# Output bias of a decoder's self-attention added by GpSimd in the last two head groups, and its output tiles spread over six steps

## The chip, the cores and the metric

The program runs on the 8 NeuronCores of one Trainium2 chip. Each core computes one batch element by itself; the cores do not talk to each other. The metric is the device time of one launch in microseconds (us), that of the slowest core.

## What is computed

One post-norm decoder layer on `x` of shape (8, 512, 512), in float32, 16 heads of 32:

```python
x = _layernorm(x + _L0_attn_ref(x, Wq, bq, Wk, bk, Wv, bv, W0, b0))          # self-attention, rotary q and k
x = _layernorm(x + _L0_xattn_ref(x, ctx_1024, ctx_1024, mask, Wq, Wk, Wv, Wo))  # cross-attention, no bias
x = _layernorm(x + _L0_ffn_ref(x, Win, bin_, W1, b1, W2, b2, Wout, bout))    # a small feed-forward
# each attention: softmax(q k^T / sqrt(32)) v over 512 keys, heads concatenated, then out @ W0 + b0
```

`b0`, the output bias of the self-attention, and the residual `x` are both added to the attention's output ahead of the first layer norm. The kernel forms `x + b0` early and adds the product later.

## The kernel before, in words

Five instruction streams are written by hand, one for each engine, and synchronise by semaphores; the order in a stream is the order in which the engine works. SyncE (SP) issues all DMAs, in its own order.

An attention runs in 16 steps (`STEPS`), four for each of four head groups (g = 0 to 3, four heads each; kt = 0 to 3 is the block of 128 keys). In step n TensorE makes four score tiles [128 keys x 512 queries] (L1265), the weighted sum of step n - 1 (L1181) and, in the first ten steps, four score tiles for the row maxima of heads needed six steps later (`max_scores`, L1158), which VectorE reduces (L847). ScalarE turns each score tile into probabilities (L652). The sum of the probabilities over the keys needs sums over four key blocks: GpSimd adds the first two blocks of a group (L473, four adds), adds a third (L480, 4, 3, 2 or 0 heads of the group, by `pool_heads`), VectorE adds the third block of the other heads (`add_third`, L892), and in group 2 the fourth too (`add_fourth`, L902). In step 4g + 5 TensorE reduces these sums (`sum_rest`, L1197). For group 2 this stands in step 13 and waits for `acc_full`, that is for the last of the four `add_fourth`; the instructions behind it in TensorE's stream, the second pair of score tiles of step 13 among them, wait with it. GpSimd's first adds of group 3 wait for these sums.

The product with the output weights is cut into tiles: `out_products(layer, t, (g,))` adds head group g to the output of query tile t, in three matmuls (L1234), and `add_residual(t)` adds two more in the cross-attention. Tiles of groups 0 and 1 fill the steps in which no maxima are left: before, groups 0 in steps 10 and 11 (two tiles each), group 1 in steps 12 to 15 (one tile each). A group's tile waits for `o_split`, which VectorE sets in `low_out` (L907, L910): for group 1 in its step 12.

The bias: SP loads `a_bo` into `o_raw` early (L357) and the rows of `x` into `res` (L371), behind the stacking DMAs that it needs for the first group and ahead of the weight load `raw<-c_wk` (L278), nine more stacking DMAs and the second group's row maxima (L326). VectorE then adds `o_raw` to `res` in its steps 0 to 3 (`between_self`, L1028), one tile of 128 rows in each, behind the step's two reductions. `o_raw` is used again by ScalarE for the first group's weighted sum (`copy_out`, L607), which therefore waits for all four adds. GpSimd splits `c_wk` in its groups 0 and 1 (L433) and does nothing between the groups 2 and 3.

Of the kernel before, what the change touches and what calls it, by code (L numbers as in the profile page):

```python
# [7 lines left out]
F32 = mybir.dt.float32  # L8
# [6 lines left out]
H = 16  # L15
# [3 lines left out]
QT = S // P  # L19
NGRP, NC = 4, 4  # L20
STEPS = NGRP * KT
# [11 lines left out]
FT = M * INNER // P  # L33
ACT_FT = (4, 5)
SELF, CROSS, FFN = 0, 1, 2


RAW = {n: i for i, n in enumerate(("v0", "k1", "ctx", "v1", "o1"))}
# [77 lines left out]
GI, XI = g_uses(), x_uses()  # L116
# [4 lines left out]
def decoder(nc, d):  # L121
    with ExitStack() as ctx:
# [3 lines left out]
        def sem(name):  # L126
            return ctx.enter_context(nc.semaphore(name))
# [6 lines left out]
        w_lo = [sb(f"w_lo{i}", [P, KT, D], F32R) for i in range(3)]  # L134
# [32 lines left out]
        b_inner, pairs = sb("b_inner", [P, FT]), sb("pairs", [P, M])  # L167


        win_hi, win_lo = (w_hi[2][:, i].rearrange("p (k m) -> p k m", k=KT) for i in range(2))  # L170
        wout_hi, wout_lo = w_hi[0][:, 0], w_hi[0][:, 1]
        g_hi, g_lo = w_lo[0][:, 0], w_lo[0][:, 1]
# [15 lines left out]
        x_in, k_raw_in = [sem(f"x_in{k}") for k in range(KT)], [sem(f"k_raw_in{k}") for k in range(KT)]  # L188
        o_raw_in, o0_hi, o0_lo = sem("o_raw_in"), sem("o0_hi"), sem("o0_lo")
        raw_in, q1_raw_in, small_in, bo_in = sem("raw_in"), sem("q1_raw_in"), sem("small_in"), sem("bo_in")  # L190
        q_raw_in = [sem(f"q_raw_in{i}") for i in range(KT)]
        table_in, res_in = [sem(f"table_in{t}") for t in range(KT)], [sem(f"res_in{t}") for t in range(QT)]
        f_in, f_out_in, fcol_in = sem("ffn_raw_in"), sem("ffn_out_bias_in"), sem("ffn_columns_in")
# [75 lines left out]
        def _(sp):  # L269
# [97 lines left out]
            stack_first_keys(SELF, 1)  # L367
            max_rows(SELF, 0)
            stack_queries(SELF, 1, range(1))
            for t in range(QT):  # L370
                sp.dma_start(res[:, t], d["x"][t]).then_inc(res_in[t], 16)  # L371
            load_raw("k1", d["c_wk"])
# [41 lines left out]
        def _(pool):  # L414
# [14 lines left out]
            def split_low(name, first=0, last=KT):  # L429

                for k in range(first, last):
                    pool.wait_ge(raw_hi, 4 * RAW[name] + k + 1)
                    pool.tensor_tensor(w_lo[SLOT[name]][:, k], raw[:, k], w_hi[SLOT[name]][:, k],  # L433
                                       ALU.subtract).then_inc(raw_lo, 1)
# [75 lines left out]
            def between_self(g):  # L510
                if g < 2:
                    split_low("k1", 2 * g, 2 * g + 2)

            attention(SELF, between_self)

# [35 lines left out]
        def _(act):  # L551
# [46 lines left out]
            def copy_out(layer, g):  # L598
                q = NGRP * layer + g
                act.wait_ge(o_full, q + 1)  # L600
                if q:

                    act.wait_ge(o_scaled, q)
                else:

                    act.wait_ge(bias_added, QT)
                act.activation(o_raw[:, :], O_ACC[:, :], ACT.Copy).then_inc(o_copied, 1)  # L607

            def round_out(layer, g):
# [190 lines left out]
        def _(dve):  # L800
# [219 lines left out]
            lead(SELF, lambda s: rotated(UNITS - 1) if s == 0 else None)  # L1020

            def between_self(n):
                if n < QT:

                    dve.wait_ge(res_in[n], 16)
                    if n == 0:
                        dve.wait_ge(bo_in, 16)
                    dve.tensor_tensor(res[:, n], res[:, n], o_raw[:, :], ALU.add).then_inc(bias_added, 1)  # L1028
                if 12 <= n < 12 + KT:
                    split_low("ctx", n - 12, n - 11)  # L1030

            attention(SELF, between_self)
            split_low("v1")
            low_cross(0)
            for t in range(QT):
# [57 lines left out]
        def _(pe):  # L1093
# [124 lines left out]
            def out_products(layer, t, groups):  # L1218

                if groups[0] == 0:  # L1220
                    if t == 0:
                        if layer == SELF:
                            pe.wait_ge(o0_lo, KT)
                        else:
                            weights_ready("o1")
                    if t % 2 == 0:
                        x_pair(("out", layer, t // 2))
                out = X[XI["out", layer, t // 2] % NX][:, 512 * (t % 2):512 * (t % 2) + 512]
                slot, ts = SLOT["o" + str(layer)], slice(P * t, P * t + P)
                for g in groups:  # L1230
                    if t == 0 or groups[0] == 0:
                        pe.wait_ge(o_split, NGRP * layer + g + 1)
                    for n, (o, w) in enumerate(((o_hi, w_hi[slot]), (o_hi, w_lo[slot]), (o_lo, w_hi[slot]))):
                        last = pe.matmul(out, o[:, g, ts], w[:, g, :], start=g == 0 and n == 0,  # L1234
                                         stop=g == NGRP - 1 and n == 2)
                if groups[-1] == NGRP - 1:
                    last.then_inc(out_full, 1)
# [18 lines left out]
            def attention(layer):  # L1256
                for n in range(STEPS):
# [24 lines left out]
                    for j in range(2):  # L1282
                        if s < H and (n or j):
                            max_scores(layer, s, j)
                        elif s >= H and n < STEPS - QT:
                            out_products(layer, 2 * (s - H) + j, (0,))
                        for a in range(1, NGRP):
                            if j == 0 and turn_step(a) == n:
                                turn_max(layer, a)
                    if n >= STEPS - QT:  # L1290
                        t = n - (STEPS - QT)
                        out_products(layer, t, (1,))
                        if layer == CROSS:
                            add_residual(t)
                weighted(layer, STEPS - 1)
                for t in range(QT):
# [164 lines left out]
```

## Time and profile before

| | |
|---|---|
| time before, median of 3 runs | 287.45 us (284.15, 287.45, 289.41) |
| the profiled execution | 285.92 us; span of its slowest core, core 5, 284.1 us |
| spans of the other cores | 276.1 to 282.4 us |
| busy on core 5 | TensorE 86%, VectorE 73%, GpSimd 54%, ScalarE 51% |
| granted TensorE clock, mean | 0.938 on core 5, 0.928 to 0.958 on the others |

The page is of core 5, the slowest. Times in the rows are us from the start of that core's span. A timeline row gives the start, the busy time, engine, line, operation, output and inputs, the count of merged instructions and, in brackets, the idle time before and what ended it.

### The profile page before, as it was taken

What the parts mean: (1) busy time and instruction counts of PE and PEld (TensorE: products, weight loads), DVE (VectorE), ACT (ScalarE), POOL (GpSimd) and SP (SyncE); (2) the same over time, 40 slices, a digit from 0 to 9 for tenths busy, and PEclk for the clock granted to TensorE, in tenths of its full rate; (3) what the DMA queues carried; (4) which work ended last, traced back from release to release, by engine and by line L of the source; (5) the groups of instructions that cost most, each with busy time, mean ns of one, the idle gap of its engine ahead of it and who ended that gap; (6) DMA issues with size and microseconds to landing.
All of it is one profiled execution on the core that took longest, in us unless ns stands there. A gap on an engine that the chain in (4) does not pass through costs nothing.

```text
span 284.1 us, 3505 instructions; the slowest of 8 cores (276.1 to 284.1 us)
## 1 busy us (share of the span) xinstructions
PE 245.7 (86%) x1162; PEld 148.8 (52%) x1162; DVE 207.1 (73%) x259; ACT 145.4 (51%) x269; POOL 153.8 (54%) x158
## 2 busy tenths in 40 slices
PE   5997945996956999989999897999999997997891
PEld 4675823873422443534488775864444453545641
DVE  1488999886599399798569614895779898355862
ACT  3444441306451566687348632347676664824553
POOL 8266676606790159938008601802995992706622
PEclk9996895898695999999999999999999999999997
DMA  5988644999920000400610897957000000000003
GB/s 130 280 242 270 141 95 101 191 234 232 276 72 2 0 2 2 150 0 2 250 46 0 193 256 178 212 129 177 11 0 6 1 2 2 0 0 1 2 1 148
DMA packets 15330, 28.69 MB, mean 101 GB/s; under 512 B 4464, under 2 KB 8816, under 8 KB 14416
## 3 DMA queue, kind: packets, MB, share of 16 engines
q1 hardware_dynamic: 15312, 28.47, 38.2%
q8 instruction: 9, 0.15, 0.2%
q14 instruction: 9, 0.07, 0.1%
HBM read 14.70 MB, written 1.05 MB: 55 GB/s over the span
## 4 chain that ended last, share of the span: by engine, by line
PE 40%; DVE 18%; POOL 16%; issue 10%; DMA 8%; SPq 4%; ACT 3%; POOLq 0%; DVEq 0%
PE g L1141 6%; POOL acc L480 6%; PE x L1158 6%; PE g L1265 5%; PE x L1234 5%; PE o_acc L1181 5%; PE g L1126 5%; POOL acc L473 5%; PE s_acc L1197 4%; DMA prob<-a_wq 3%; DVE res L1028 3%; DVE w_lo L813 2%; DMA prob<-xT 2%; DVE values L827 2%; SPq L310 2%
## 5 line engine op out<-in xcount | busy, mean ns | idle before, releaser
L847 DVE TENSOR_REDUCE neg_max<-x 128x2 f32<-128x1024 f32 x64 | 75.7, 1214 | 25.0 <-PE x L1158 24.8
L652 ACT ACTIVATE prob<-g 128x512 f32<-128x512 f32 x128 | 69.6, 597 | 46.4 <-PE g L1265 45.3
L473 POOL TENSOR_TENSOR acc<-prob 128x512 f32<-128x512 f32 x32 | 42.1, 1346 | 39.5 <-PE s_acc L1197 23.2
L1265 PE MATMUL g<-q_stack,k_stack 98*128 98x512 f32 x128 | 47.9, 448 | 2.7 <-DMA q_stack<-neg_rows 2.2
L1158 PE MATMUL x<-k_stack,q_stack 96*128 96x512 f32 x128 | 41.2, 425 | 8.9 <-DVE neg_max L847 6.9
L1265 PEld LDWEIGHTS g<-q_stack,k_stack 98*128 98x128 f32 x128 | 22.9, 195 | 37.6 <-ACT prob L652 27.6
L1181 PE MATMUL o_acc<-prob,values 128*32 128x512 f32 x256 | 35.8, 633 | 0.3
L1158 PEld LDWEIGHTS x<-k_stack,q_stack 96*128 96x128 f32 x128 | 24.8, 202 | 17.3 <-DVE neg_max L847 9.8
L480 POOL TENSOR_TENSOR acc<-acc,prob 128x512 f32<-128x512 f32 x18 | 25.4, 1443 | 0.0
L1126 PE MATMUL g<-x_hi,w_hi 128*128 128x512 f32 x48 | 21.1, 440 | 4.1 <-ACT prob L580 2.1
L492 POOL TENSOR_TENSOR ln<-bn_mv,eps 128x1 f32<-128x1 f32 x12 | 2.7, 228 | 35.3 <-DVE bn_mv L934 35.3
L1126 PE MATMUL g<-x_hi,w_lo 128*128 128x512 f32 x48 | 20.4, 425 | 0.0
L1141 PE MATMUL g<-w_hi,x_hi 128*128 128x512 f32 x32 | 14.1, 442 | 7.2 <-DVE w_lo L813 6.1
L1126 PE MATMUL g<-x_lo,w_hi 128*128 128x512 f32 x48 | 20.3, 423 | 0.0
L1234 PE MATMUL x<-w_hi,o_hi 128*128 128x512 f32 x32 | 13.4, 418 | 2.7 <-DVE o_lo L910 1.7
L1126 PEld LDWEIGHTS g<-x_hi,w_hi 128*128 128x128 f32 x48 | 10.1, 211 | 8.1 <-DVE x_lo L1001 3.1
L1141 PE MATMUL g<-w_hi,x_lo 128*128 128x512 f32 x32 | 13.4, 418 | 0.0
L1141 PE MATMUL g<-w_lo,x_hi 128*128 128x512 f32 x32 | 13.3, 414 | 0.0
L1234 PE MATMUL x<-w_hi,o_lo 128*128 128x512 f32 x32 | 12.6, 393 | 0.0
L1234 PE MATMUL x<-w_lo,o_hi 128*128 128x512 f32 x32 | 12.5, 391 | 0.0
L1141 PEld LDWEIGHTS g<-w_hi,x_hi 128*128 128x128 f32 x32 | 6.5, 204 | 10.0 <-DVE w_lo L813 7.3
L596 ACT ACTIVATE values<-g 128x512 f32<-128x512 f32 x8 | 4.7, 591 | 13.0 <-PE g L1141 13.0
(169 smaller groups left out, 459.4 us busy)
## 6 DMA issues: line engine op xcount, KB each, us to landing
k_stack<-prob SPq DMA_DIRECT2D x36, 128.0 KB, 2.6
q_stack<-o_hi SPq DMA_DIRECT2D x16, 128.0 KB, 3.2
q_stack<-acc SPq DMA_DIRECT2D x14, 128.0 KB, 2.3
k_stack<-prob SPq DMA_DIRECT2D x6, 256.0 KB, 3.7
prob<-xT SPq DMA_DIRECT2D x4, 256.0 KB, 5.8
acc<-rotary SPq DMA_DIRECT2D x2, 512.0 KB, 8.0
prob<-a_wq SPq DMA_DIRECT2D x4, 256.0 KB, 8.0
res<-rotary SPq DMA_DIRECT2D x2, 512.0 KB, 10.8
```

The lines of the kernel that those rows point to most:

```text
L473: pool.tensor_tensor(acc[:, c], prob[:, slot_of(KT * g), c], prob[:, slot_of(KT * g + 1), c], ALU.add).then_inc(acc_added, 1)
L480: pool.tensor_tensor(acc[:, c], acc[:, c], prob[:, slot_of(KT * g + 2), c], ALU.add).then_inc(acc_added, 1)
L652: act.activation(prob[:, slot_of(n), c], G[i % NG][:, :], ACT.Exp, scale=SCALE).then_inc(g_evac, 1)
L847: dve.reduce_max(neg_max[:, a % 2, col:col + 2], X[n % NX][:, :].rearrange("p (t k) -> p t k", t=2), AX.X, negate=True).then_inc(x_done, 1)
L1028: dve.tensor_tensor(res[:, n], res[:, n], o_raw[:, :], ALU.add).then_inc(bias_added, 1)
L1126: one = pe.matmul(out[:, :], w[:, k, ms], x[:, k, :], start=m == 0, stop=m == 3 * KT - 1)
L1141: one = pe.matmul(out[:, :], x[:, k, ts], w[:, k, :], start=n == 0, stop=n == 3 * KT - 1)
L1158: last = pe.matmul(out[:, 512 * t:512 * t + 512], q_stack[0:96, s, q0:q0 + P], k_stack[0:96, s, :], start=True, stop=True)
L1181: last = pe.matmul(O_ACC[32 * c:32 * c + 32, :], values[:, kt, HD * h:HD * h + HD], prob[:, slot_of(n), c], start=kt == 0, stop=kt == KT - ...
L1197: last = pe.matmul(S_ACC[32 * c:32 * c + 32, :], ones[:, :], src[:, c], start=start, stop=stop, tile_position=(0, 32 * c))
L1234: last = pe.matmul(out, o[:, g, ts], w[:, g, :], start=g == 0 and n == 0, stop=g == NGRP - 1 and n == 2)
L1265: pe.matmul(g_bank(("score", layer, n, c))[:, :], k_stack[0:98, slot, P * kt:P * kt + P], q_stack[0:98, slot, :], start=True, stop=True).t ...
```

## The change

The bias vector is copied by a DMA from `o_raw` into a buffer of its own (`bo_rows`, a part of the weights' low halves that the value products have finished with), and the four adds move to GpSimd: tiles 0 and 1 behind its work for head group 2, tiles 2 and 3 behind that for group 3. ScalarE's `copy_out` waits for the copy instead of the adds. VectorE waits for the adds at the end of the attention. The output tiles of groups 0 and 1 are issued by a table over steps 10 to 15, in both attentions.

```diff
+FILL = {10: ((0, 0),), 11: ((1, 0),), 12: ((2, 0), (3, 0)), 13: ((0, 1),), 14: ((1, 1), (2, 1)), 15: ((3, 1),)}
...
+        bo_rows = w_lo[2][:, 0].bitcast(F32)
...
@@ SP
             stack_queries(SELF, 1, range(1))
+            sp.wait_ge(g_evac, GI["v", SELF, QT - 1] + 1)
+            sp.wait_ge(bo_in, 16)
+            sp.dma_start(bo_rows, o_raw[:, :]).then_inc(bo_kept, 16)
             for t in range(QT):
                 sp.dma_start(res[:, t], d["x"][t]).then_inc(res_in[t], 16)
             load_raw("k1", d["c_wk"])
@@ GpSimd
             def between_self(g):
                 if g < 2:
                     split_low("k1", 2 * g, 2 * g + 2)
+                    return
+                if g == 2:
+                    pool.wait_ge(bo_kept, 16)
+                for t in range(2 * g - 4, 2 * g - 2):
+                    pool.wait_ge(res_in[t], 16)
+                    pool.tensor_tensor(res[:, t], res[:, t], bo_rows, ALU.add).then_inc(bias_added, 1)
@@ ScalarE, copy_out
-                    act.wait_ge(bias_added, QT)
+                    act.wait_ge(bo_kept, 16)
@@ VectorE
             def between_self(n):
-                if n < QT:
-
-                    dve.wait_ge(res_in[n], 16)
-                    if n == 0:
-                        dve.wait_ge(bo_in, 16)
-                    dve.tensor_tensor(res[:, n], res[:, n], o_raw[:, :], ALU.add).then_inc(bias_added, 1)
                 if 12 <= n < 12 + KT:
                     split_low("ctx", n - 12, n - 11)
             attention(SELF, between_self)
+            dve.wait_ge(bias_added, QT)
             split_low("v1")
@@ TensorE, out_products
-                    if t == 0 or groups[0] == 0:
+                    if t == 0:
                         pe.wait_ge(o_split, NGRP * layer + g + 1)
@@ TensorE, attention
-                        elif s >= H and n < STEPS - QT:
-                            out_products(layer, 2 * (s - H) + j, (0,))
                         for a in range(1, NGRP):
                             if j == 0 and turn_step(a) == n:
                                 turn_max(layer, a)
-                    if n >= STEPS - QT:
-                        t = n - (STEPS - QT)
-                        out_products(layer, t, (1,))
-                        if layer == CROSS:
+                    for t, group in FILL.get(n, ()):
+                        out_products(layer, t, (group,))
+                        if layer == CROSS and group:
                             add_residual(t)
```

## Rows read from the trace of the kernel before

**Rows 1.** Spans and mean granted clock of three cores, from the view of all cores

```profile
core 4: 280.1 us, clock 0.946
core 5: 284.1 us, clock 0.938
core 6: 282.4 us, clock 0.928
```

**Rows 2.** The bias adds on core 5, then core 6: duration ns min/median/max, first and last start

```profile
L1028 DVE TENSOR_TENSOR res<-res,o_raw x4: 669/676/7759, 72.7 to 91.8; 128x512 f32<-128x512 f32 x4
L1028 DVE TENSOR_TENSOR res<-res,o_raw x4: 681/872/1419, 71.4 to 83.8; 128x512 f32<-128x512 f32 x4
```

**Rows 3.** Timeline of core 5 around the second bias add: VectorE, then GpSimd, then TensorE

```profile
78.43 7.76 DVE L1028 TENSOR_TENSOR res<-res,o_raw 128x512 f32<-128x512 f32 x1
...
78.19 5.02 POOL L480 TENSOR_TENSOR acc<-acc,prob 128x512 f32<-128x512 f32 x4
83.13 2.51 POOL L433 TENSOR_TENSOR w_lo<-raw,w_hi 128x512 fp32r<-128x512 f32 x2
...
87.88 2.35 PE L1158 MATMUL x<-k_stack,q_stack 96*128 96x512 f32 x4 [6.04 <-DVE neg_max L847]
```

**Rows 4.** Core 6, 66 to 90 us: who waited for whom, us in total, times, longest

```profile
PEld g L1265 <- DMA q_stack<-neg_rows: 2.0, 2, 1.5
ACT w_hi L555 <- DMA raw<-c_wk: 1.9, 1, 1.9
```

**Rows 5.** Core 6: SP's issue of a weight, then TensorE's first score tiles of step 4

```profile
68.66 0.38 SPq L278 DMA_DIRECT2D raw<-c_wk  x1
...
83.06 1.22 PE L1265 MATMUL g<-q_stack,k_stack 98*128 98x512 f32 x2 [0.73 <-DMA q_stack<-neg_rows]
```

**Rows 6.** Core 6 in 2 us: busy time by engine, granted clock, DMA share, GB/s

```profile
78.00:80.00 2.00, 0.53 (x5) 0.19 (x1) 2.00 (x2) 1.57 (x3) 2.00 (x3) 1.00 1.03 258
```

**Rows 7.** Core 6, self-attention, steps 10 to 13: VectorE, then GpSimd, then TensorE

```profile
113.20 5.20 DVE L892 TENSOR_TENSOR acc<-acc,prob 128x512 f32<-128x512 f32 x2
118.99 2.48 DVE L902 TENSOR_TENSOR acc<-acc,prob 128x512 f32<-128x512 f32 x4
...
114.70 2.54 POOL L480 TENSOR_TENSOR acc<-acc,prob 128x512 f32<-128x512 f32 x2
122.86 6.37 POOL L473 TENSOR_TENSOR acc<-prob 128x512 f32<-128x512 f32 x4 [5.61 <-PE s_acc L1197]
...
119.12 0.50 PE L1234 MATMUL x<-w_hi,o_hi 128*128 128x512 f32 x1 [1.00 <-DVE o_lo L907]
121.62 1.07 PE L1197 MATMUL s_acc<-acc,ones 128*32 128x512 f32 x8
```

**Rows 8.** The nearest GpSimd operation to the moved adds: bias of the feed-forward, core 5

```profile
L546 POOL TENSOR_TENSOR res<-res,raw x4: 1275/1283/1293, 262.4 to 266.1; 128x512 f32<-128x512 f32 x4
```

**Rows 9.** Core 6, cross-attention, steps 12 and 13: TensorE, then VectorE

```profile
234.31 0.80 PE L1234 MATMUL x<-w_hi,o_hi 128*128 128x512 f32 x1 [2.17 <-DVE o_lo L910]
...
236.62 1.00 PE L1265 MATMUL g<-q_stack,k_stack 98*128 98x512 f32 x2
...
238.43 1.04 PE L1197 MATMUL s_acc<-acc,ones 128*32 128x512 f32 x8
...
239.97 0.39 PE L1234 MATMUL x<-w_hi,o_hi 128*128 128x512 f32 x1
...
241.13 0.62 PE L1265 MATMUL g<-q_stack,k_stack 98*128 98x512 f32 x2
...
234.18 2.48 DVE L902 TENSOR_TENSOR acc<-acc,prob 128x512 f32<-128x512 f32 x4
```

**Rows 10.** Granted clock (third number from the end) on core 6, then twice on core 5

```profile
234.00:237.40 3.40, 3.08 (x7) 2.15 (x7) 2.94 (x7) 0.12 (x1) 0.00 (x0) 0.50 0.00 0
86.00:89.50 3.50, 1.62 (x3) 0.99 (x4) 3.47 (x7) 0.00 (x0) 0.00 (x0) 0.51 0.02 5
89.50:93.00 3.50, 3.50 (x16) 1.27 (x19) 2.92 (x4) 1.08 (x2) 0.00 (x0) 0.52 0.00 0
```

More of the change, by code:

```diff
@@ L190, in decoder @@
         raw_in, q1_raw_in, small_in, bo_in = sem("raw_in"), sem("q1_raw_in"), sem("small_in"), sem("bo_in")
+        bo_kept = sem("bo_kept")
         q_raw_in = [sem(f"q_raw_in{i}") for i in range(KT)]
```

## The prediction

> **What bounds the kernel now.** I read the view of all cores first. The slowest core ends at 284.1 us, the next at 282.4, a third at 280.1 [rows 1]: whatever helps core 5 alone is worth at most the 1.7 us to core 6. Then the chain of waits of core 5, where one bias add stands with almost 8 us. The rows of that line say why it is only there: on core 5 three of the four adds take about 0.67 us and one takes 7.76, on core 6 none takes more than 1.42 [rows 2], and the other six cores look like core 6. The timeline shows what holds the one: it starts at 78.43, 0.24 us after GpSimd began six operations without a gap, which end at 85.64, and it ends 0.55 us after them; TensorE, which needs the maxima behind it, waits 6.04 us [rows 3]. So an add on VectorE can be held beside a run of GpSimd's adds, and in a bad moment until the run ends; the reductions in the same steps are not held.
>
> So two questions decide: what bounds the first four steps on the cores that had no such stall, and where GpSimd's new adds fall.
>
> *First group, other cores.* On core 6 the waits end with transfers, not with VectorE: ScalarE stands 1.9 us for `raw<-c_wk` and TensorE 2.0 us in all for the second group's row maxima [rows 4]; its step 4 starts at 83.06, released by that transfer [rows 5]. The DMA engines are full at that time (share 1.03 at 258 GB/s) [rows 6]. Cores 0, 2 and 3 show the same two releasers; cores 1, 4 and 7 run there at TensorE's pace.
>
> *Steps 10 to 13.* In the self-attention VectorE's pair of third-block adds takes 5.20 us instead of about 1.3: it starts at 113.20 and stands until GpSimd's run ends at 114.70 + 2.54 = 117.24. This is so on seven of the eight cores. Then `low_out` and the four fourth-block adds follow without a gap and end at 121.47, and TensorE's sums start at 121.62 [rows 7]. TensorE's wait of 1.00 us for the split in step 12 [rows 7] is therefore not the last one: 2.5 us later it comes to the sums, which are ready only just then. In the cross-attention the wait in step 12 is 2.17 us, and the sums start at 238.43 though their input was ready at 234.18 + 2.48 = 236.66 [rows 9].
>
> **The change, part by part.**
>
> *Bias adds leave VectorE.* Core 5 loses its stall and is no longer the slowest; the other cores wait for transfers or TensorE, so 0.67 us less of VectorE in a step is worth nothing there. On the profiled execution: -1.7 us, from core 5 to core 6. `copy_out`'s wait changes its cause but ends nothing: the adds end before it on core 6.
>
> *The copy on SP's queue.* Besides one more issue and a wait for the last value tile, 256 KB more (128 partitions of 2 KB) pass through the full engines ahead of `res`, `raw<-c_wk`, nine stacking transfers and the row maxima. At 258 GB/s [rows 6] that is 1.0 us, and step 4 of core 6 starts that much later; 0 if the copy fits a gap, about 1.7 with an issue of some 0.6 us that nothing hides. I take 1.1, since the engines are full.
>
> *Adds in group 2.* One such GpSimd operation takes 1.28 us [rows 8], its pitch in a run is 1.25 (5.02 / 4) [rows 3]. Both buffers are loaded some 40 us before, so two adds follow directly at 117.24 and lengthen the run to 119.7. VectorE's add, which stands until the run ends, is 2.5 us later, so are the four adds behind it (VectorE still does all of this in one piece), and TensorE's sums start at 124.1 instead of 121.6. Queued behind them: the second pair of score tiles of step 13 and all later steps; GpSimd's first adds of group 3 wait for the sums too. Bounds: 0 if VectorE gets in early and finishes first; 2.5 if the run is simply longer. I take 2.5, since core 5's stall outlasted six operations of a run.
>
> The Trainium skill (SBUF — State Buffer, "SBUF: two separate sides") says that the shared port pair is an exclusive lock held for one whole instruction, the other engine blocking until then. By that VectorE would get in behind one operation, and the sum for this part would be 1.7 rather than 2.5 (two operations of about 1.25, less what VectorE has left when they end). The rows of core 5 stand against it as far as a run goes: one add stood through six operations [rows 3].
>
> *Adds in group 3.* Two times 1.28 us [rows 8] behind the run that ends at 122.86 + 6.37 = 129.2 [rows 7]. GpSimd has nothing more to do until the first layer norm, and VectorE's new wait is ahead of the split of `v1`, behind all of the attention. Price 0; without that cover up to 2.6 us on VectorE's last split of the attention.
>
> *Tiles.* Step 12 now runs tiles that are ready, step 13 the first of group 1. TensorE reaches the sums earlier and waits there instead: in the self-attention nothing is won, since the sums were bound by VectorE. Ahead of the sums four tiles of group 1 become none, so behind them stand four instead of three: one more tile, 0.7 us by three fifths of the 1.16 us that five matmuls take [rows 9]; some of it falls into gaps, I take 0.5. In the cross-attention core 6 gains 238.43 - 236.66 = 1.8, less one tile with its residual, 1.16: -0.6. The dropped waits of later tiles were met already.
>
> *The clock.* After the wait of 2.17 us in the cross-attention the granted clock of core 6 stood at 0.50 (1.2 of 2.4 GHz) from 234.0 to 237.4; five matmuls took 2.31 us (234.31 to 236.62) against 1.16, and the pair of score tiles and what follows it lost another 0.4: 1.5 us in all [rows 9, 10]. After core 5's 6.04 us it stood at 0.51 for 7 us [rows 3, 10], which at the same rate is 3.0. TensorE will wait in the self-attention's step 13 for about 2.5 + 1.1 = 3.6 us (with step 12's wait gone). I take 2.2, between the two. In the cross-attention a wait of about 2.0 us moves to step 13, and the slow stretch may or may not come with it: -0.6 to +0.9; I take +0.2.
>
> **Sum.** 285.9 - 1.7 + 1.1 + 2.5 + 0.5 + 2.2 + 0.2 = 290.7 us. The profiled execution lies 1.5 us below the median of the three runs (287.45), whose lowest, 284.15, is just what core 6 would have given (284.2); the others probably hold such a stall on a slower core. Against the median 290.7 is 1.1% more.
>
> **Rivals.**
>
> 1. *VectorE was the bound of the first group everywhere.* Then the freed 3 to 5 us shorten it on each slow core. For it: VectorE is busy 2.00 of 2.00 us at 78 to 80 on core 6 [rows 6]. Against it: the waits name transfers [rows 4]. It gives about 282: core 6 at 284.2, less some 5 us, leaves core 4 (280.1 + 1.8 = 281.9) as the slowest, and then part of the later losses: 279 to 284.
>
> 2. *The moved adds are covered.* VectorE gets in between GpSimd's operations, as it does on core 6 in the first group (1.42 at most [rows 2]), and TensorE's wait stays too short for a slow clock. Then 284.2 + 1.1 + 0.5 and 0 to 1.7: 285 to 288. It is also what the skill's lock gives: one operation at a time.
>
> 3. *Slower: the clock stays low through the rest of the attention.* Place: TensorE behind the sums of step 13, self-attention. If 0.5 holds for 10 us instead of the 4 to 5 that I count, the price is about 4.6 instead of 2.2, with the cross-attention's slow stretch 0.7 more: 290.7 + 2.4 + 0.7 = 293.8. It decides once the clock is still 0.5 seven us after the sums. For it: TensorE is the bound there, with hardly a gap. Against: each slow stretch shown here behind a wait of 2 us was half as long.
>
> **How the numbers follow.** Forecast (288 to 293) 0.43, rival 1 0.14, rival 2 0.23, rival 3 0.18, with 0.02 for anything else. The range goes from rival 1's middle to just above rival 3: 282.5 to 294.5. A difference within 2% of the median, 281.7 to 293.2, is about what a measurement here can't tell from none. Faster than that: half of rival 1 and a little, 0.09. Slower: two thirds of rival 3 and the top of the forecast, with what a slower core than 6 may add, 0.20. Same: 0.71.
>
> **What would show it.** Right: no bias add on VectorE and no wait of several us for maxima in steps 2 to 4; step 4 starting about 83 to 84 us on all cores, released by the row maxima's transfer; GpSimd's run in group 2 two operations longer, VectorE's pair of adds about 7.7 us instead of 5.2; TensorE idle some 3.6 us ahead of the sums of step 13, released by `add_fourth`, and half the clock behind it. Wrong: step 4 at 79 to 80 us on the cores that were slow there (rival 1), or VectorE's pair no longer than before (rival 2), or the sums of step 13 starting where they did.

## The result and the profile after

The changed kernel takes 289.52 us (median of four; 288.02 to 295.49) against 286.45 us for the kernel before (median of four; 284.15 to 289.41): a ratio of 1.016, interval 1.009 to 1.024. It is slower, by 3.1 us between the medians and by 4.6 us if the ratio is taken; whether by more than 2% the interval leaves open. The forecast was 290.7.

The ratios leave out executions over 1.5% above a kernel's fastest, and with them some in which a single core is several us longer, as core 5 was in [rows 1]. A *mean span* therefore stands beside them: the mean, over all executions, of the spans of all cores with a granted clock above 0.88. It is 279.4 us for the kernel before (374 spans in three later groups of runs: 279.5, 278.8, 279.6; standard error 0.2) and 283.8 for the changed one (30 spans, standard error 0.5). Core 0, the slowest of the profiled execution, had a granted clock of 0.857; the changed kernel's rows below are of cores 4 to 7.

All cores, the three that answer to [rows 1], and the slowest:

```profile
core 0: 293.7 us, clock 0.857
...
core 4: 279.2 us, clock 0.958
core 5: 286.9 us, clock 0.937
core 6: 288.1 us, clock 0.936
```

The prediction was worked out for core 6. It went from 282.4 [rows 1] to 288.1, by 5.7 us, and the changed kernel's rows say where.

**First group.** Core 6, 66 to 84 us: SP's copy, its weight load, ScalarE's wait for that weight, the first score tiles of step 4 (to set against [rows 4, 5]):

```profile
66.63 0.54 SPq L377 DMA_DIRECT2D w_lo<-o_raw  x1
...
69.35 0.37 SPq L283 DMA_DIRECT2D raw<-c_wk  x1
...
79.11 0.63 ACT L569 ACTIVATE w_hi<-raw 128x512 fp32r<-128x512 f32 x1 [3.82 <-DMA raw<-c_wk]
...
83.56 1.22 PE L1274 MATMUL g<-q_stack,k_stack 98*128 98x512 f32 x2 [0.30 <-DMA q_stack<-neg_rows]
```

ScalarE waits 3.8 us for the weight instead of 1.9, and step 4 starts at 83.56 instead of 83.06. Core 5 has lost its stall: its step 4 starts at 83.56 too, where it was 90.03. On the other seven cores it starts at 83.08 in the mean, against 82.42.

**Self-attention, steps 10 to 15.** The same core (to set against [rows 7]): TensorE's first score tiles of step 10, then VectorE, GpSimd, and TensorE from the sums of step 13 to the first score tiles of step 15:

```profile
108.98 0.68 PE L1274 MATMUL g<-q_stack,k_stack 98*128 98x512 f32 x2
...
113.58 7.70 DVE L906 TENSOR_TENSOR acc<-acc,prob 128x512 f32<-128x512 f32 x2
121.86 2.49 DVE L916 TENSOR_TENSOR acc<-acc,prob 128x512 f32<-128x512 f32 x4
...
115.08 2.54 POOL L488 TENSOR_TENSOR acc<-acc,prob 128x512 f32<-128x512 f32 x2
117.57 2.56 POOL L526 TENSOR_TENSOR res<-res,w_lo 128x512 f32<-128x512 f32 x2
...
124.49 1.47 PE L1206 MATMUL s_acc<-acc,ones 128*32 128x512 f32 x8 [3.06 <-DVE acc L916]
125.89 1.22 PE L1274 MATMUL g<-q_stack,k_stack 98*128 98x512 f32 x2
...
131.79 0.63 PE L1274 MATMUL g<-q_stack,k_stack 98*128 98x512 f32 x2
```

The two bias adds (L526) stand right behind GpSimd's third-block adds and end at 120.13 (117.57 + 2.56); VectorE's pair ends 1.15 us later, at 121.28, and takes 7.70 us instead of 5.20. It is one add of the pair that is held, for 7.10 us. All the adds of this line on core 6 (duration ns min/median/max):

```profile
L906 DVE TENSOR_TENSOR acc<-acc,prob x6: 680/986/7097, 102.6 to 236.2; 128x512 f32<-128x512 f32 x6
```

Counted from the start of step 10, which takes every earlier shift out, the sums start at +15.51 (124.49 - 108.98); in the kernel before it was +13.02 (121.62 - 108.60). That is 2.49 us. From the sums to step 15 it takes 7.30 us instead of 5.37 (126.99 - 121.62).

Three cores (0, 2, 6) show this order. On the other five the two engines take turns; core 4 is one of them, VectorE, GpSimd, TensorE:

```profile
109.78 2.55 DVE L906 TENSOR_TENSOR acc<-acc,prob 128x512 f32<-128x512 f32 x2
113.94 5.75 DVE L916 TENSOR_TENSOR acc<-acc,prob 128x512 f32<-128x512 f32 x4
...
115.13 3.41 POOL L526 TENSOR_TENSOR res<-res,w_lo 128x512 f32<-128x512 f32 x2
...
119.83 1.94 PE L1206 MATMUL s_acc<-acc,ones 128*32 128x512 f32 x8 [2.20 <-DVE acc L916]
```

VectorE's pair takes only 2.55 us there, but its four fourth-block adds take 5.75 instead of 2.5, GpSimd's bias adds 1.7 each, and the sums start at +14.65. That is 1.64 us later than the +13.01 that this core had before, when its VectorE was held. Where the engines took turns before (core 0: pair 2.53 us, fourth-block adds 3.58, sums at +12.49), two bias adds thus make 2.16 us.

**The clock behind it.** Core 6, granted clock (third number from the end) behind the late sums of the self-attention and of the cross-attention:

```profile
125.00:128.40 3.40, 3.40 (x14) 2.03 (x7) 2.36 (x4) 1.60 (x3) 2.29 (x2) 0.50 0.00 0
128.40:131.80 3.40, 3.40 (x19) 1.88 (x19) 2.89 (x3) 2.49 (x5) 3.40 (x3) 0.99 0.02 5
...
241.10:244.50 3.40, 3.28 (x11) 1.39 (x12) 1.47 (x5) 0.59 (x2) 1.18 (x1) 0.50 0.02 5
```

Core 7 had no such stretch in the self-attention, so it gives the price. Its sums and its first score tiles of step 15:

```profile
124.78 1.07 PE L1206 MATMUL s_acc<-acc,ones 128*32 128x512 f32 x8 [2.21 <-DVE acc L916]
...
130.85 0.63 PE L1274 MATMUL g<-q_stack,k_stack 98*128 98x512 f32 x2
```

That is 6.07 us from sums to step 15, 0.70 more than the 5.37 before: the one more output tile. Six cores, core 6 among them, took 7.3, another 1.2 us for the half clock (1.2 of 2.4 GHz); core 4, where the clock stayed low twice as long, took 8.66, that is 2.6.

**Cross-attention.** Core 6, steps 10 to 15 (to set against [rows 9]): TensorE's step 10, VectorE's fourth-block adds, the sums, step 15:

```profile
227.09 0.68 PE L1274 MATMUL g<-q_stack,k_stack 98*128 98x512 f32 x2
...
238.59 2.48 DVE L916 TENSOR_TENSOR acc<-acc,prob 128x512 f32<-128x512 f32 x4
...
241.22 1.93 PE L1206 MATMUL s_acc<-acc,ones 128*32 128x512 f32 x8 [2.02 <-DVE acc L916]
...
249.87 0.62 PE L1274 MATMUL g<-q_stack,k_stack 98*128 98x512 f32 x2
```

The sums start at +14.13 instead of +15.77 (238.43 - 222.66), but what follows them takes 8.65 us instead of 6.07: a tile with its residual more, and the half clock now behind the sums. The balance is +0.94. Core 6 does not stand for all here: like cores 0, 2 and 4 it had half the clock in step 12 of the kernel before, and the other four had not. From step 10 to step 15 cores 3 and 5 went from 19.97 us to 22.9, core 4 from 21.9 to 21.4; in the mean of cores 2 to 7 it is 20.9 before and 22.3 after.

On core 6: 0.38 (step 10 starts at 108.98 instead of 108.60), 2.49, 1.93 and 0.94 are 5.74 us, the whole of its 5.7; between the two attentions it took 0.36 us less, behind the second 0.34 more.

### The profile page after: what moved, and what is told of

Its sections match the earlier page's. It is cut to its first block, busy times and chain, and to the rows that moved or that the text cites. A ratio compares the mean times of both kernels' runs of the same rounds, so it can differ in the third digit from the quotient of the medians.

```text
span 293.7 us, 3506 instructions; the slowest of 8 cores (279.2 to 293.7 us)
## 1 busy us (share of the span) xinstructions
PE 259.4 (88%) x1162; PEld 157.8 (54%) x1162; DVE 201.0 (68%) x255; ACT 145.9 (50%) x269; POOL 158.9 (54%) x162
## 3 DMA queue, kind: packets, MB, share of 16 engines
HBM read 14.70 MB, written 1.05 MB: 54 GB/s over the span
## 4 chain that ended last, share of the span: by engine, by line
PE 44%; DVE 16%; POOL 15%; issue 10%; SPq 7%; DMA 4%; ACT 2%; POOLq 0%; DVEq 0%
PE g L1150 8%; PE x L1167 6%; PE g L1274 6%; POOL acc L481 6%; PE g L1135 5%; PE o_acc L1190 5%; PE x L1243 5%; PE s_acc L1206 4%; POOL acc L488 4%; SPq L315 3%; DMA prob<-a_wq 2%; DVE values L841 2%; DVE w_lo L827 2%; DMA q_stack<-neg_rows 2%; ACT res L679 2%
## 5 line engine op out<-in xcount | busy, mean ns | idle before, releaser
L1274 PE MATMUL g<-q_stack,k_stack 98*128 98x512 f32 x128 | 49.6, 465 | 3.5 <-ACT prob L666 2.8
L1274 PEld LDWEIGHTS g<-q_stack,k_stack 98*128 98x128 f32 x128 | 24.1, 207 | 41.0 <-ACT prob L666 27.5
L1167 PE MATMUL x<-k_stack,q_stack 96*128 96x512 f32 x128 | 42.2, 437 | 2.8 <-issue 2.0
L1190 PE MATMUL o_acc<-prob,values 128*32 128x512 f32 x256 | 38.1, 670 | 0.2
L1167 PEld LDWEIGHTS x<-k_stack,q_stack 96*128 96x128 f32 x128 | 26.6, 213 | 9.9 <-issue 2.6
L1135 PE MATMUL g<-x_hi,w_hi 128*128 128x512 f32 x48 | 20.3, 423 | 5.5 <-DVE x_lo L1015 3.2
L1150 PE MATMUL g<-w_lo,x_hi 128*128 128x512 f32 x32 | 14.1, 441 | 0.0
L1243 PE MATMUL x<-w_lo,o_hi 128*128 128x512 f32 x32 | 13.4, 419 | 0.0
L1206 PE MATMUL s_acc<-acc,ones 128*32 128x512 f32 x64 | 9.9, 689 | 3.8 <-DVE acc L916 3.2
L458 POOL TENSOR_TENSOR prob<-prob,acc 128x512 fp32r<-128x512 f32 x2 | 2.5, 1273 | 18.8 <-ACT prob L594 18.8
```

The lines of the kernel that those rows point to most:

```text
L1135: one = pe.matmul(out[:, :], w[:, k, ms], x[:, k, :], start=m == 0, stop=m == 3 * KT - 1)
L1150: one = pe.matmul(out[:, :], x[:, k, ts], w[:, k, :], start=n == 0, stop=n == 3 * KT - 1)
L1167: last = pe.matmul(out[:, 512 * t:512 * t + 512], q_stack[0:96, s, q0:q0 + P], k_stack[0:96, s, :], start=True, stop=True)
L1190: last = pe.matmul(O_ACC[32 * c:32 * c + 32, :], values[:, kt, HD * h:HD * h + HD], prob[:, slot_of(n), c], start=kt == 0, stop=kt == KT - ...
L1206: last = pe.matmul(S_ACC[32 * c:32 * c + 32, :], ones[:, :], src[:, c], start=start, stop=stop, tile_position=(0, 32 * c))
L1274: pe.matmul(g_bank(("score", layer, n, c))[:, :], k_stack[0:98, slot, P * kt:P * kt + P], q_stack[0:98, slot, :], start=True, stop=True).t ...
```

## The experiments

The table gives all kernels; "sums" is the start of step 13's sums in the self-attention after the start of step 10, on cores where VectorE's pair stood through GpSimd's run, then on cores where the engines took turns, with their number. Standard errors of the mean spans of the other kernels are 0.3 to 0.6. The sums are read from one execution of each kernel.

| kernel | median us | ratio to before, interval | mean span | sums, us |
|---|---|---|---|---|
| before | 285.5 to 286.8 | | 279.4 | 13.0 (7), 12.5 (1) |
| changed | 289.5 | 1.016 [1.009, 1.024] | 283.8 | 15.5 (3), 14.65 (5) |
| bias_only | 290.1 | 1.014 [1.010, 1.019] | 283.3 | 16.6 to 17.1 (4), 14.7 (4) |
| tiles_only | 289.5 | 0.989 [0.982, 0.997] | 280.8 | 13.0 (4), 12.5 (4) |
| adds_g3 | 284.9 | 0.996 [0.991, 1.001] | 279.4 | 13.0 (2), 12.5 (6) |
| g3_old | 286.3 | 1.002 [0.997, 1.007] | 279.6 | 13.0 (7), 12.5 (1) |
| g2_gated | 286.6 | 1.007 [1.001, 1.013] | 280.7 | 13.0 (2), 12.5 (6) |
| adds_g2 | 293.9 | 1.032 [1.024, 1.040] | 286.1 | 17.95 (4), 15.7 (4) |
| copy_late | 290.1 | 1.017 [1.009, 1.025] | 283.1 | 15.5 (4), 14.65 (4) |
| wk_first | 290.0 | 1.016 [1.008, 1.023] | 282.9 | 15.5 (6), 14.65 (2) |
| loads_late | 285.8 | 0.986 [0.978, 0.994] | 279.3 | 15.5 (4), 14.65 (4) |
| g3_late | 284.5 | 1.000 [0.994, 1.007] | 276.8 | 13.0 (2), 12.5 (6) |
| g3_late_old | 282.8 | 0.991 [0.984, 0.999] | 275.6 | 13.0 (8) |
| res_first | 281.2 | 0.984 [0.978, 0.990] | 274.8 | 13.0 (7), 12.5 (1) |

### One part at a time

**bias_only**: the changed kernel with the old order of the tiles.

```diff
+                        elif s >= H and n < STEPS - QT:
+                            out_products(layer, 2 * (s - H) + j, (0,))
...
-                    for t, group in FILL.get(n, ()):
-                        out_products(layer, t, (group,))
...
+                    if n >= STEPS - QT:
+                        t = n - (STEPS - QT)
+                        out_products(layer, t, (1,))
...
```

> The changed kernel with the output tiles issued as before (groups 0 in steps 10 and 11, group 1 one tile each in steps 12 to 15); only the bias is moved. Theory (two GpSimd adds lengthen the run in group 2 and VectorE's adds wait for them): on cores 0, 2 and 6 VectorE's pair of third-block adds takes 7.7 us and TensorE's sums of step 13 in the self-attention come 2.5 us later than before, the cross-attention is as before (steps 10 to 14 together 20 to 22 us). Core 6 then ends about 3 us above the 282.4 of before, at 285 to 287; ratio to the kernel before 1.003 to 1.015. Rival (the late tiles made the loss, since TensorE has none of group 1 left ahead of the sums): the sums of step 13 come at most 1 us later and the time is that of before or below, ratio 0.985 to 1.000.

Core 0, VectorE's pair, then TensorE's first tile of group 1 and the sums:

```profile
112.58 7.64 DVE L906 TENSOR_TENSOR acc<-acc,prob 128x512 f32<-128x512 f32 x2
...
120.94 0.80 PE L1243 MATMUL x<-w_hi,o_hi 128*128 128x512 f32 x1 [3.45 <-DVE o_lo L921]
...
124.60 1.03 PE L1206 MATMUL s_acc<-acc,ones 128*32 128x512 f32 x8
```

The pair is 7.64 us with the old tiles as well, so the rival (the tiles make the loss) falls: the bias part alone has nearly the whole of it, 283.3 in the mean span. With the old order TensorE meets VectorE's delay at the split in step 12 (3.45 us) and runs a tile and score tiles mostly at half the clock behind it (granted clock 0.57 from 120.9 to 124.6), so the sums come later still (+16.64, 3.6 us later than before, where 2.5 was expected); with the table it meets it at the sums. Core 6, expected at 285 to 287 us, ended at 279.3.

**tiles_only**: the kernel before with the table.

```diff
-                        elif s >= H and n < STEPS - QT:
-                            out_products(layer, 2 * (s - H) + j, (0,))
...
+                    for t, group in FILL.get(n, ()):
+                        out_products(layer, t, (group,))
...
```

> The kernel before with the output tiles of groups 0 and 1 issued by the table over steps 10 to 15; the bias adds stay on VectorE. Theory of the prediction: the sums of the self-attention stay bound by VectorE, so +0.5 us there, and -0.6 to +0.9 in the cross-attention: ratio 0.998 to 1.005. Rival, from the trace of the changed kernel (its cross-attention, which has no bias add, took 22.8 us for steps 10 to 14 on core 6 against 21.8 and 22.9 on core 5 against 20.0): the tiles alone cost 1 to 3 us in the cross-attention, ratio 1.005 to 1.012, with VectorE's third-block adds ahead of the sums of step 13 as late as before and TensorE waiting 2 us for them.

The mean span rises by 1.4 us (280.8 against 279.4), the size of the rival, but the sums of the self-attention stand at the same two places, +13.0 and +12.5. Three more pairs of kernels differ only in the tiles: 283.8 against 283.3, 279.4 against 279.6 and 276.8 against 275.6, so the table costs between nothing and 1.4 us, 0.8 in the mean of the four. The ratio of 0.989 lies below both expectations, while the median is 289.5 us against 286.8; the profile has two cores, 0 and 5, on which a bias add on VectorE stood. The bias adds of core 5 (duration ns min/median/max):

```profile
L1029 DVE TENSOR_TENSOR res<-res,o_raw x4: 669/676/7619, 71.0 to 90.1; 128x512 f32<-128x512 f32 x4
```

Over this profile and that of before it is one add on each of 3 of 16 cores, of 7.6 to 7.8 us beside a GpSimd run of six.

**g3_old**: what is left of the bias part when nothing is added in group 2; the old tiles, as in bias_only, and:

```diff
+                if g < 3:
                     return
-                if g == 2:
-                    pool.wait_ge(bo_kept, 16)
-                for t in range(2 * g - 4, 2 * g - 2):
+                pool.wait_ge(bo_kept, 16)
+                for t in range(QT):
```

> The changed kernel without its two losses in the later steps: all four GpSimd adds behind the work for group 3 and the output tiles issued as before; the copy stays ahead of the loads. What is left of the change is that VectorE has no bias adds and that a copy passes ahead. Theory (VectorE's add was held for 5 to 8 us on about one core in ten, and the copy costs 0.5 to 1.1): mean span within 1 us of the 279 of the kernel before, but no core beyond 284 us, and the time 1 to 3 us below the kernel before, ratio 0.990 to 1.000 with a narrower scatter. Rival (VectorE's adds held back the first group on all cores): mean span 2 us or more below the kernel before.

The mean span is that of before (279.6), as the theory had it, but the time is not 1 to 3 us below (1.002), and 7 of 92 spans lie above 284. The longest spans are rarer, 21 of 374 above 285.5 us before and 1 of 160 in this kernel and adds_g3; that the copy ahead of the loads takes back what this gives would fit, and is not shown.

### Group 2

**adds_g3**: the changed kernel, its table too, with the adds as in the diff above.

> The changed kernel with all four GpSimd bias adds behind its work for head group 3, none in group 2. Theory (adds in group 2 delay VectorE): VectorE's pair of third-block adds is back at 5.2 us, the sums of step 13 in the self-attention come 1.5 to 2.5 us earlier than in the changed kernel and the half clock behind them goes or shortens; the four adds (5.1 us) end before VectorE needs them. Time 2.5 to 4.5 us below the changed kernel, ratio to before 1.000 to 1.007. Rival (the late sums come from the tiles and from TensorE's own order): the sums come as late as in the changed kernel and the ratio stays 1.012 to 1.02.

The mean span falls by 4.4 us to 279.4. Core 2, where the engines take turns: VectorE, TensorE's sums, GpSimd's four bias adds:

```profile
117.14 3.58 DVE L916 TENSOR_TENSOR acc<-acc,prob 128x512 f32<-128x512 f32 x4
...
120.86 1.06 PE L1206 MATMUL s_acc<-acc,ones 128*32 128x512 f32 x8
...
128.44 5.91 POOL L526 TENSOR_TENSOR res<-res,w_lo 128x512 f32<-128x512 f32 x4
```

The fourth-block adds take 3.58 us where they took 5.75 on such a core, the sums are at +12.48, and no wait follows the four adds. VectorE's pair is back at 5.2 us on two cores and takes 2.5 on the six that take turns. So the tiles did not make the sums late.

**g2_gated**: the adds stay in group 2, but behind VectorE's.

```diff
                 if g == 2:
                     pool.wait_ge(bo_kept, 16)
+                    pool.wait_ge(acc_full, NC)
```

> The changed kernel with one more wait: GpSimd begins its two bias adds of group 2 only when VectorE has finished the last add_fourth of that group; everything else, the tiles and the adds' number and place in the stream, is the same. Theory (the loss in step 13 comes from the overlap of these adds with VectorE's, not from their own time): VectorE's pair of third-block adds is back at 5.2 us on cores that held it for the whole run and at 2.55 on the others, TensorE's sums come 1.5 to 2.5 us earlier than in the changed kernel, and the mean span of the cores falls by 2.5 to 4.5 us from 283.8 to 279.3 to 281.3; GpSimd's adds of group 3 start about 1.2 us later, which costs under 1. Rival (an added 2.5 us of GpSimd work in group 2 costs its time wherever it stands, since group 3 waits for it): mean span stays within 1.5 us of 283.8.

Core 0, VectorE's pair, GpSimd's bias adds, TensorE's sums:

```profile
113.73 5.18 DVE L907 TENSOR_TENSOR acc<-acc,prob 128x512 f32<-128x512 f32 x2
...
122.12 2.85 POOL L527 TENSOR_TENSOR res<-res,w_lo 128x512 f32<-128x512 f32 x2 [4.36 <-issue]
...
122.13 1.07 PE L1207 MATMUL s_acc<-acc,ones 128*32 128x512 f32 x8 [0.56 <-DVE acc L917]
```

The same two adds, in the same place of the stream, but not beside VectorE's adds: the pair is back at 5.18 us, the sums at +13.0 and +12.5, and the mean span falls by 3.1 to 280.7. The rival, that 2.5 us more of GpSimd cost their time anywhere in this group, is out; some 1.3 us against adds_g3 remain (standard error 0.5). GpSimd starts group 3 later, at +15.4 instead of +13.8 in the mean, but steps 10 to 15 take as long as in adds_g3, so where the rest goes is not shown.

**adds_g2**: a double dose, all four in group 2.

```diff
+                if g != 2:
                     return
-                if g == 2:
-                    pool.wait_ge(bo_kept, 16)
-                for t in range(2 * g - 4, 2 * g - 2):
+                pool.wait_ge(bo_kept, 16)
+                for t in range(QT):
```

> The changed kernel with all four GpSimd bias adds in group 2, none in group 3: a double dose. Theory for the cores on which VectorE's pair of third-block adds stood through the whole run (7.7 us with two adds): it stands through the longer run too, 10.2 us, and the sums come another 2.5 us later. For the cores on which the two engines took turns (pair 2.55 us, four fourth-block adds 5.75 us): VectorE's four adds are still 5.75 us, since only two of the bias adds come to stand between them, and the sums come at most 0.5 us later. Mean span 1 to 2.5 us above 283.8. Rival (each added operation costs its 1.25 us on every core, whatever the order): the sums come 2.5 us later on all cores, mean span 3 to 4.5 us higher.

Core 0, on which VectorE was held: its pair, GpSimd's bias adds, the sums. Then core 1, on which the engines took turns: VectorE's four fourth-block adds, GpSimd's bias adds, the sums:

```profile
112.21 10.14 DVE L906 TENSOR_TENSOR acc<-acc,prob 128x512 f32<-128x512 f32 x2
...
116.21 4.99 POOL L526 TENSOR_TENSOR res<-res,w_lo 128x512 f32<-128x512 f32 x4
...
125.57 1.93 PE L1206 MATMUL s_acc<-acc,ones 128*32 128x512 f32 x8 [5.52 <-DVE acc L916]
```

```profile
115.21 6.81 DVE L916 TENSOR_TENSOR acc<-acc,prob 128x512 f32<-128x512 f32 x4
116.39 6.75 POOL L526 TENSOR_TENSOR res<-res,w_lo 128x512 f32<-128x512 f32 x4
...
122.17 1.93 PE L1206 MATMUL s_acc<-acc,ones 128*32 128x512 f32 x8 [3.27 <-DVE acc L916]
```

Where VectorE was held, the sums went from +13.0 without adds to +15.5 with two and +17.95 with four: 2.5 us for each two, through runs of three, five and seven operations. Where they took turns it is +12.5, +14.65, +15.7: the first two cost 2.15, the next two 1.05. That last step was expected at 0.5 or less, and missed. The mean span rose by 2.3.

### First group

**copy_late**: only the copy behind the second group's maxima.

```diff
...
             max_rows(SELF, 1)
...
+            sp.dma_start(bo_rows, o_raw[:, :]).then_inc(bo_kept, 16)
             max_rows(SELF, 2)
```

> The changed kernel with only the copy of the bias (256 KB) moved behind the second group's row maxima; the four loads of x stay where they were. Theory of the prediction (1.1 us for the copy through full DMA engines): steps 3 and 4 together get 1 us shorter in the mean over the cores, mean span 282.7 against 283.8, time 1 us below the changed kernel. Rival (the order of transfers matters, not their bytes: the copy's wait for the value products and its place ahead of the loads holds up SP's queue, and the weight lands several us late): mean span falls by 3 us or more, as it did with copy and loads both late (279.3).

The mean span falls by 0.7, within its error (0.7); step 4 starts at 82.90 in the mean of the eight cores, against 83.14. The copy costs some tenths of a us by these two numbers, not several us.

**wk_first**: the weight ahead of copy and loads.

```diff
+            load_raw("k1", d["c_wk"])
...
             sp.dma_start(bo_rows, o_raw[:, :]).then_inc(bo_kept, 16)
             for t in range(QT):
                 sp.dma_start(res[:, t], d["x"][t]).then_inc(res_in[t], 16)
-            load_raw("k1", d["c_wk"])
```

> The changed kernel with the weight load raw<-c_wk issued ahead of the copy and the four loads of x instead of behind them; the stacking transfers and the second group's row maxima still follow all of them, so the bytes ahead of the maxima are the same. Theory of the prediction (the bytes ahead of the row maxima set the start of step 4): ScalarE's wait for the weight goes, but step 4 still starts at 82.5 to 84 us, released by the maxima, and the mean span falls by at most 1 us from 283.8. Rival (ScalarE's wait for the weight is what holds the group: the exponentials stand behind the split in its stream and TensorE waits for score banks): step 3 takes 3.2 to 4.5 us instead of 7.5 to 9 on the cores that start early, and the mean span falls by 3 to 4.5 us, as with the late loads.

Core 4, who waited for whom at 66 to 86 us (us in total, times, longest), and its step 4:

```profile
PEld g L1274 <- DMA q_stack<-neg_rows: 4.6, 1, 4.6
PE g L1274 <- DMA q_stack<-neg_rows: 4.1, 1, 4.1
```

```profile
82.12 1.22 PE L1274 MATMUL g<-q_stack,k_stack 98*128 98x512 f32 x2 [4.11 <-DMA q_stack<-neg_rows]
```

ScalarE's wait for the weight is gone and its time stands at the row maxima instead; step 4 starts at 82.91 in the mean. So that wait did not set step 4. What is ahead of the maxima in the queue does, as the next run shows.

**loads_late**: copy and the four loads of `x` behind the maxima.

```diff
...
             max_rows(SELF, 1)
...
+            sp.dma_start(bo_rows, o_raw[:, :]).then_inc(bo_kept, 16)
+            for t in range(QT):
+                sp.dma_start(res[:, t], d["x"][t]).then_inc(res_in[t], 16)
             max_rows(SELF, 2)
```

> The changed kernel with the copy of the bias and the four loads of x issued behind the second group's row maxima, so that 1.25 MB less pass ahead of the weight, the stacking transfers and the maxima. Theory (the DMA engines bound the first group): ScalarE's wait for the weight and TensorE's for the maxima of the second group go and step 4 starts at 80 to 82 us instead of 83.5 on core 6; time 1.5 to 3 us below the changed kernel, ratio to before 1.005 to 1.011. Rival (the time of the first group is TensorE's and VectorE's own, the transfers only end last by chance): step 4 starts within 0.5 us of the changed kernel's and the ratio stays at 1.015.

Core 0, the first score tiles of step 4, which no longer wait for a transfer:

```profile
80.13 0.63 PE L1274 MATMUL g<-q_stack,k_stack 98*128 98x512 f32 x2
```

Step 4 starts at 80.86 in the mean, 2.3 us earlier, and the mean span falls by 4.5; the ratio, 0.986, is well below the 1.005 to 1.011 expected. The half clock that followed the wait goes too: in steps 3 and 4 the granted clock fell to half on six of the changed kernel's cores and falls on none here, and the two steps took 11.7 us in the mean and take 7.4.

### Both together

**g3_late** (adds in group 3, late loads, table) and **g3_late_old** (the same, old tiles):

> The changed kernel with both cures: all four GpSimd adds behind the work for group 3, and copy and loads of x behind the second group's row maxima. If the two losses lie in different places and add up (4.4 us each in the mean span: 283.8 to 279.4 and to 279.3), the mean span is 274 to 276, the time 279 to 281.5 and the ratio to the kernel before 0.975 to 0.985. If they share their time (TensorE's gain in the first group is waited away later, at the transfers of the next groups), the mean span stays at 277 to 279 and the ratio at 0.985 to 0.995.

> As the run before it in this list, with the output tiles issued as in the kernel before (two of group 0 in steps 10 and 11, one of group 1 in steps 12 to 15). Theory (without VectorE's delay the table costs one tile behind the sums, 0.5 us in each attention, as the kernel with the tiles alone had a mean span of 280.8 against 279.5): mean span 0.5 to 1.3 us below that of the run with the table. Rival (the table helps as soon as VectorE is no longer late, because TensorE's wait for the split in step 12 goes): mean span 0.5 us or more above it.

The two gains lie in different stages, but the mean span of 276.8 is 1.9 above their sum (283.8 - 4.4 - 4.5 = 274.9), between the two expectations, and the ratio of 1.000 is worse than either: part of the gain is not kept. The profiles say where: from step 15 of the self-attention to step 0 of the cross-attention it takes 57.7 us in the mean of g3_late's cores, with half the clock on five of them, and 55.4 in loads_late, with half the clock on none. What TensorE waits for there was not followed. The old order is 1.2 us better and beats the kernel before (0.991). Its cross-attention still has the wait that [rows 9] show.

**res_first**: the four residuals of the cross-attention ahead of that wait.

```diff
-                        out_products(layer, t, (1,))
-                        if layer == CROSS:
-                            add_residual(t)
+                        if layer == CROSS and t == 0:
+                            for i in range(QT):
+                                add_residual(i)
+                        out_products(layer, t, (1,))
```

> The kernel with the adds in group 3, the late loads and the old order of the output tiles, and one thing more: in the cross-attention the four residual sums of the output tiles (eight matmuls, 1.9 us) stand ahead of the first tile of group 1 in step 12, where TensorE waits 1.2 to 2.2 us for the split. Theory (that wait is the last one there): step 12 no longer waits, steps 13 to 15 lose one residual each, mean span 1.0 to 1.8 us below the 275.6 of the kernel without it. Rival (VectorE is the bound of these steps, as in the self-attention): TensorE waits as long at the sums of step 13, mean span within 0.5 us.

Core 4's first tile of group 1 in the cross-attention, in g3_late_old and then in res_first:

```profile
225.28 0.50 PE L1243 MATMUL x<-w_hi,o_hi 128*128 128x512 f32 x1 [2.17 <-DVE o_lo L924]
```

```profile
230.77 0.50 PE L1243 MATMUL x<-w_hi,o_hi 128*128 128x512 f32 x1 [0.34 <-DVE o_lo L924]
```

The wait falls from 2.17 to 0.34 us, but the mean span only by 0.8, less than the 1.0 to 1.8 expected and hardly more than its error (0.7). The sums come 0.2 us earlier than in g3_late_old on this core (+14.15 against +14.36), as they then start 0.15 us behind VectorE's last add (230.64 + 2.48 = 233.12; 233.27). From there to step 15 it takes 0.4 us less, with the later residuals gone. It is the fastest kernel of the study: 281.2 us, 1.6% below the kernel before.

## Why the prediction held in its total, and where its steps were off

1. **Core 5's stall goes (-1.7): shown**, and core 6 is the slowest of the cores with a clock above 0.88. But the stall is no property of core 5: in tiles_only it is on cores 0 and 5. What it was worth was read from one execution and is not shown: g3_old has this step and the next together, and its ratio of 1.002 (0.997 to 1.007) can't be told from the -0.6 us forecast, nor from nothing.
2. **The copy through full engines (+1.1): size too large.** Step 4 of core 6 came 0.5 us later; copy_late puts the copy alone at 0.2 us by the start of step 4 and at 0.7 by the mean span, which is no more than its error. That transfers ahead of the maxima bound the first group, against rival 1, is shown by wk_first and loads_late: 1.25 MB out of the way gave 4.5 us. Step 4 started at 83 to 84 us on six cores, and at 82.62 and 81.61 on cores 3 and 4. VectorE's adds out of the way gave nothing like the 3 to 5 us of rival 1.
3. **The adds in group 2 (+2.5): right on three cores of eight**, to 0.01 us. On the other five the engines took turns, and on core 4 the sums were 1.64 us late. The step that failed is the choice of one mode for all cores, from rows that showed the held one. Two modes are in the kernel before too: seven cores at +13.0, one at +12.5. The Trainium skill (SBUF — State Buffer, "SBUF: two separate sides") states that the engine that starts first has the shared port pair for its whole instruction, and that the other blocks. In their order the cores that take turns agree with this, the cores on which one add of VectorE stood through five operations of GpSimd (7.10 us) do not. That the 1.64 us are close to the 1.7 worked out in the prediction is luck: two bias adds cost 2.15 us in turns, and 0.5 of that came back because core 4 had been held before.
4. **One more tile behind the sums (+0.5): 0.70 measured**, on core 7; the 0.7 worked out there was right and the discount for gaps wrong. Before, one tile of group 1 stood ahead of the sums, and not four, as the prediction has it; the three behind them that became four are counted rightly.
5. **Half the clock behind the wait (+2.2): mis-sized.** It came on seven of eight cores, and cost 1.2 on six of them, below the lower bound of 1.5, and 2.6 on one. The prediction let the cost grow with the wait, and that is the step that failed: TensorE waited 3.06 us on core 6 (3.6 forecast), 2.20 on core 4, where the clock stayed low twice as long, and 2.21 on core 7, where it did not fall.
6. **Cross-attention (+0.2): mis-sized the other way**, 0.94 on core 6, at the upper bound, and -0.5 to +2.9 on the others of cores 2 to 7. The sums moved up by 1.64 us (1.8 forecast), but the half clock that had stood in step 12 now stands behind the sums with one more tile in it.

Core 6 was forecast 6.5 us longer and became 5.7 longer: two terms too high by 0.7 and 1.0, and two too low, by 0.2 and 0.7. That the total came so close is in part luck: these errors cancel, and core 6 was one of the three cores on which VectorE was held. Rival 2 (covered, 285 to 288) had the order of the engines right for five cores, not the cost: turns are no cover. Rival 3 (clock low through the attention) is not seen on core 6: its clock was back at 0.99 after 128.4.

## What to carry to other kernels

GpSimd adds have to be put where VectorE has no adds on the critical path, not only where GpSimd is idle: two of them beside VectorE's cost 4.4 us in the mean span (2.5 with the late loads: 279.3 against 276.8), four of them one head group later were followed by no wait, and a wait (g2_gated) that only keeps the two apart won back 3.1 of the 4.4. Ahead of a group's input, ask what else is in the queue: loads that were needed late and issued early, and the copy with them, cost 2.7 to 4.5 us here (adds_g3 against g3_late, the changed kernel against loads_late). And where one core of eight carries a stall, look at more executions before its loss is booked as a gain.

## What was not expected of the hardware

VectorE and GpSimd adds that overlap have two modes, and cores of one execution differ in them. Held: one VectorE add waits until GpSimd's run ends (7.6 to 7.8 us beside six operations; a pair of 5.20, 7.70 and 10.14 us beside three, five and seven of GpSimd). Turns: an operation of GpSimd and one of VectorE alternate with a pitch of 1.7 us, where a run of GpSimd has 1.25 while VectorE is held. In both modes VectorE's first add starts about 0.25 us ahead of the GpSimd operation that it meets (113.58 and 113.84 on core 6, 109.78 and 110.04 on core 4 of the changed kernel), so that start does not tell them apart. The order of the output tiles goes with it: where no bias add ran beside VectorE's adds in group 2, VectorE was held on 29 of 32 cores with the old order (before, g3_old, g3_late_old, res_first) and on 10 of 32 with the table (tiles_only, adds_g3, g2_gated, g3_late); where bias adds ran there, on 25 of 48. What decides stays open, and was not tried.
